# Two-layer graph attention on one core: x_bias a slot ahead in four buffers, and the two ends of the item list reordered

## The chip, the cores and the metric

One NeuronCore of one Trainium2 chip runs the whole program as a single launch. The metric is the device time in microseconds. Each time quoted is that of one execution or the median of several; the profile is of one further execution and gives times within its own span.

## The reference, cut to what matters

Input are 32 graphs of 256 nodes with 256 features (x, fp32) and 32 integer adjacency matrices of 256 x 256. Two layers of the same form run one after the other, the second on the output of the first:

```python
Q = x @ Wq;  K = x @ Wk;  V = x @ Wv
sc = einsum('bld,bmd->blm', Q, K) / sqrt(256)
sc = where(adj == 0, -inf, sc)
w = softmax(sc, axis=-1)
out = einsum('blm,bmd->bld', w, V)
y = x + out @ Wo + bo
x = (y - mean(y)) * rsqrt(var(y) + 1e-5) * gamma + beta
```

## The kernel before, in words

**Items and slots.** One graph in one layer is an item; there are 64. `ORDER` lists them: eight graphs of layer 0, two of layer 1, then by turns two of layer 0 and two of layer 1, and six of layer 1 at the end. Item k has the number n = k. Every engine runs a loop over slots k = 0 to 63 (`run_slots`), and in slot k it does pieces of several items: the scores of item k, the projection of item k+1 or k+2, the weighted average of item k-2, the layer norm of item k-3 and so on. Nothing schedules at run time. The order on each engine is the order in which its `slot` function is written, and semaphores tie the engines together: an engine stands still at a wait, with all that is behind it in its queue.

**One item on the engines.** Wq and Wk are combined into one matrix A, Wv and Wo into one matrix C, for each layer. Every fp32 operand of TensorE is split into a high half (ScalarE, fp32r) and a low half (the rest, VectorE or GpSimd), and a product is three matmuls: low x high, high x low, high x high. For an item:
- `xt_hi` (ScalarE) and `xt_lo` (GpSimd, but for the first graph): the halves of x transposed. Layer 0 reads x transposed from DRAM (`xt_in`).
- `ps_h` (TensorE): h = A times x transposed. Items 10 to 61 (`PAIRED`) come in pairs of one layer, n even and n+1; `project_pair` computes one half of the rows for both items of a pair in six matmuls of 512 columns. ScalarE and VectorE take the bank `ps_h` away as `hc_hi` and `hc_lo`, and the next projection waits until `hc_lo` is done (`wait_items(pe, h_lo_done, it, lag=1)`), as there is one bank.
- `ps_sv` (TensorE): scores and values together, in two row halves c = 0, 1 of six matmuls of 512 columns each. VectorE masks the scores and takes the row minimum (`mask_scores`), ScalarE takes the exponential into `prob` and copies the values to `v_hi`, VectorE makes `v_lo`.
- prob is transposed, by TensorE into the bank `ps_pt` and from there by ScalarE and VectorE to `pt_hi` and `pt_lo`; or, for the even items 8 to 56 (`BY_BLOCKS`), by VectorE in 32 x 32 blocks (`p_blocks`), a write to DRAM (`p_bounce`), four reads back (`p_mid`, shown as w_WvT or w_Wo), and then `pt_hi` by ScalarE and `pt_lo` by GpSimd.
- `ps_o` or `ps_xt` (TensorE): the average, two slots on. VectorE adds `x_bias` = x + bo (GpSimd) in place (`residual`, line 900), ScalarE squares, VectorE adds up the variance and centres, GpSimd takes the power (`rstd`), ScalarE scales (`normal`) and GpSimd adds beta: to `x_out` in layer 1, or to `x_mid` in layer 0.

**From layer 0 to layer 1.** `x_mid` (six buffers, shown by the names w_WqT, w_WkT, w_WvT, w_Wo of the weight buffers that they reuse) is transposed on the way to layer 1: `blocks_of_mid` (VectorE, line 958), a write to DRAM (`bounce`), four reads into `xt_mid` (SyncE's queue), then `xt_hi` and `xt_lo` of the layer-1 item. `block_slot(j)` says in which slot VectorE and SyncE do this for item j: one slot after `beta_slot(j)`, in which GpSimd adds beta; for items 54 and 55 (`prompt`) in the same slot. `x_first(n, k)` says whether the halves of x of item n are made at the start of the slot or, if false, after the other work of the slot (on GpSimd after add_beta, on ScalarE after the squares).

**Loads.** SyncE issues every transfer, in the order written. At the start stands a list of 26 loads; in slot k it then loads `xt_in` for the graph four ahead, once `xt_lo` of item k has freed the buffer, and `x_in` and `adj_in` once item k-2 has used theirs.

**GpSimd's slot.** In the order written: the low half of x if first, the low half of prob if by blocks, `bias_of_x(it, k)` of its own item k, `add_beta` of item k-4, the low half of x if not first, `rstd` of item k-3. `x_bias` has three buffers, so `bias_of_x` waits for the residual of item k-3 (`wait_items(pool, y_done, it, lag=3)`).

**The first pair.** Slot 9 (k = PAIRED.start - 1) computes both halves of the pair (10, 11). The half with `item(10)` is done at its usual place; the other, `project_pair(item(11), 1)`, is issued between the two row halves of the scores of item 9, and ScalarE and VectorE drain it between theirs.

## Time and profile before

| | us |
|---|---|
| median of 3 runs (408.83 to 409.29) | 409.04 |
| the profiled execution | 409.53 |
| its span | 407.7 |
| TensorE busy in the span | 389.1 (95%) |
| VectorE busy | 343.9 (84%) |
| ScalarE busy | 318.2 (78%) |
| GpSimd busy | 321.3 (79%) |

The span is what the profiler's rows cover; the execution's own time is 1.8 us longer, and the profiled execution was 0.5 us slower than the median. PE is TensorE, PEld its weight loads, DVE VectorE, ACT ScalarE, POOL GpSimd, SPq the queue that issues transfers. The page's clock row has a dip in only two places, at about 360 us and at the very end; elsewhere the granted clock is full.

### The profile page before, as it was taken

The numbers are of one execution on the slowest core, as the hardware profiler recorded it, in microseconds if no ns is written. First come the engines' busy times: TensorE is split into PE (matmuls) and PEld (weight loads), VectorE is DVE, ScalarE is ACT, GpSimd is POOL, SyncE is SP. The second block draws the span as 40 slices with busy tenths as digits, with TensorE's granted clock in tenths as the row PEclk, the third lists the DMA queues.
The fourth block names the chain that finished last, engine by engine and source line by source line (L and its number), as shares of the span: only waits on it lengthen the run. The fifth ranks groups of instructions, "written<-read, shape, count | busy, mean of one in ns | idle before, by whom it ended". The sixth has DMA issues, their size and how long they took to land. (4 is left out here: it accounts for less than half of the span.)

```text
span 407.7 us, 8347 instructions
## 1 busy us (share of the span) xinstructions
PE 389.1 (95%) x2206; PEld 339.8 (83%) x2206; DVE 343.9 (84%) x1229; ACT 318.2 (78%) x963; POOL 321.3 (79%) x286
## 2 busy tenths in 40 slices
PE   7989998899999999999999999999999999979992
PEld 7978997687888888888888888888888888868891
DVE  1548999798898979999898988899898998859897
ACT  3457768769988887879888897889888887858783
POOL 0636677788989888998989898998989898666682
PEclk9999999999999999999999999999999999989998
DMA  8983146455555646565656555566555352422122
GB/s 244 330 257 126 41 149 208 153 155 189 187 190 179 207 137 199 168 187 192 186 177 207 187 185 149 176 194 198 179 183 182 105 165 74 136 80 91 51 80 78
DMA packets 78975, 66.88 MB, mean 164 GB/s; under 512 B 6864, under 2 KB 71632, under 8 KB 78928
## 3 DMA queue, kind: packets, MB, share of 16 engines
q1 hardware_dynamic: 78928, 66.35, 51.6%
q8 instruction: 18, 0.29, 0.4%
q14 instruction: 29, 0.24, 0.2%
HBM read 42.99 MB, written 23.33 MB: 163 GB/s over the span
## 5 line engine op out<-in xcount | busy, mean ns | idle before, releaser
L777 ACT ACTIVATE prob<-ps_sv,neg_max 128x256 f32<-128x256 f32 x128 | 60.7, 474 | 53.7 <-DVE neg_max L886 53.6
L585 PE MATMUL ps_sv<-hc_hi,xt_lo 128*128 128x512 f32 x252 | 99.2, 394 | 0.0
L585 PE MATMUL ps_sv<-hc_lo,xt_hi 128*128 128x512 f32 x252 | 98.3, 390 | 0.0
L585 PE MATMUL ps_sv<-hc_hi,xt_hi 128*128 128x512 f32 x252 | 98.2, 390 | 0.0
L886 DVE CUSTOM_DVE_ANT_0 ps_sv<-ps_sv,mask 128x256 f32<-128x256 f32 x128 | 54.4, 426 | 17.2 <-PE ps_sv L585 17.0
L1039 POOL TENSOR_TENSOR xt_lo<-xt_in,xt_hi 128x512 fp32r<-128x512 f32 x31 | 40.4, 1303 | 32.1 <-ACT xt_hi L700 31.9
L738 ACT ACTIVATE normal<-centred,rstd 128x256 f32<-128x256 f32 x124 | 56.4, 509 | 5.6 <-POOL rstd L1083 5.6
L1036 POOL TENSOR_TENSOR xt_lo<-xt_mid,xt_hi 128x512 fp32r<-128x512 f32 x32 | 41.9, 1310 | 20.8 <-ACT xt_hi L696 20.8
L585 PEld LDWEIGHTS ps_sv<-hc_hi,xt_hi 128*128 128x128 f32 x252 | 47.4, 188 | 10.1
L585 PEld LDWEIGHTS ps_sv<-hc_hi,xt_lo 128*128 128x128 f32 x252 | 47.5, 189 | 9.8
L835 DVE TENSOR_TENSOR v_lo<-ps_sv,v_hi 128x512 fp32r<-128x512 f32 x64 | 43.2, 675 | 14.7 <-ACT v_hi L784 14.7
L585 PEld LDWEIGHTS ps_sv<-hc_lo,xt_hi 128*128 128x128 f32 x252 | 47.5, 189 | 9.7
L1083 POOL TENSOR_TENSOR rstd<-var_eps,minus_half 128x2 f32<-128x2 f32 x64 | 45.6, 714 | 6.7 <-DVE var_eps L852 6.7
L784 ACT ACTIVATE v_hi<-ps_sv 128x256 fp32r<-128x256 f32 x128 | 48.5, 379 | 0.0
L527 PE MATMUL ps_h<-xt_hi,a_lo 128*128 128x512 f32 x104 | 43.9, 422 | 4.6 <-POOL xt_lo L1036 2.4
L835 DVE TENSOR_TENSOR hc_lo<-ps_h,hc_hi 128x512 fp32r<-128x512 f32 x62 | 41.9, 675 | 6.7 <-ACT hc_hi L689 5.6
L1077 POOL TENSOR_TENSOR x_bias<-x_in,bo 128x512 f32<-128x512 f32 x32 | 42.0, 1314 | 5.4 <-DVE ps_xt L900 2.7
L1066 POOL TENSOR_TENSOR x_out<-normal,beta 128x512 f32<-128x512 f32 x30 | 38.8, 1296 | 3.5 <-ACT normal L738 3.5
L527 PE MATMUL ps_h<-xt_lo,a_hi 128*128 128x512 f32 x104 | 41.5, 399 | 0.0
L527 PE MATMUL ps_h<-xt_hi,a_hi 128*128 128x512 f32 x104 | 41.3, 397 | 0.0
L475 PE MATMUL ps_o<-v_hi,pt_lo 128*128 128x256 f32 x128 | 36.8, 287 | 2.2 <-DVE pt_lo L835 1.2
L689 ACT ACTIVATE hc_hi<-ps_h 128x512 fp32r<-128x512 f32 x62 | 36.8, 593 | 2.5 <-PE ps_h L475 1.5
(157 smaller groups left out, 1127.4 us busy)
## 6 DMA issues: line engine op xcount, KB each, us to landing
xt_in<-in_x_t_dram SPq DMA_DIRECT2D x32, 256.0 KB, 3.2
adj_in<-in_adj_dram SPq DMA_DIRECT2D x32, 256.0 KB, 4.1
x_in<-in_x_dram SPq DMA_DIRECT2D x32, 256.0 KB, 3.9
bounce<-blocks SPq DMA_DIRECT2D x32, 256.0 KB, 3.1
xt_mid<-bounce SPq DMA_DIRECT2D x128, 64.0 KB, 2.1
out_dram<-x_out SPq DMA_DIRECT2D x30, 256.0 KB, 2.4
p_bounce<-p_blocks SPq DMA_DIRECT2D x25, 256.0 KB, 2.1
w_WvT<-p_bounce SPq DMA_DIRECT2D x52, 64.0 KB, 2.0
```

The source lines that it names most:

```text
L527: last = nc.tensor.matmul(ps_h[:], a[it.layer][:, f, rows], xt[:, first:first + 2, f, :], start=(i == 0), stop=(i == len(terms) - 1))
L585: last = nc.tensor.matmul(ps_sv[it.n2][:, c, :, :], u[:, f, rows], h_and_c(w, k, f), start=(i == 0), stop=(i == len(terms) - 1))
L738: last = nc.scalar.activation(normal[it.n2][:, c, :], centred[it.n2][:, c, :], ACT.Identity, scale=rstd[it.n2][:, c:c + 1])
L777: last = nc.scalar.activation(prob[it.n2][:, c, :], ps_sv[it.n2][:, c, 0, :], ACT.Exp, scale=-1.0, bias=neg_max[it.n2][:, c:c + 1], accum_ ...
L784: last = nc.scalar.activation(v_hi[it.n3][:, c, :], ps_sv[it.n2][:, c, 1, :], ACT.Copy)
L835: nc.vector.tensor_tensor(dst, src, hi.bitcast(F32), ALU.subtract).then_inc(done, 1)
L886: nc.vector.tensor_tensor_reduce(out=ps_sv[it.n2][:, c, 0, :], in0=ps_sv[it.n2][:, c, 0, :], in1=mask[it.mask][:, c, :], scale=1.0, scalar ...
L1036: nc.gpsimd.tensor_tensor(by_block(xt_lo[it.n8]), of_blocks(xt_mid[it.b2]), by_block(xt_hi[it.n8]).bitcast(F32), ALU.subtract).then_inc(xt ...
L1039: nc.gpsimd.tensor_tensor(xt_lo[it.n8][:], xt_in[it.b4][:], xt_hi[it.n8][:].bitcast(F32), ALU.subtract).then_inc(xt_lo_done, 1)
L1066: nc.gpsimd.tensor_tensor(x_out[it.b2][:], normal[it.n2][:], per_row(beta[1]), ALU.add).then_inc(out_done, 1)
L1077: nc.gpsimd.tensor_tensor(x_bias[it.n3][:], src[:], per_row(bo[it.layer]), ALU.add).then_inc(x_bias_done, 1)
L1083: nc.gpsimd.tensor_tensor(rstd[it.n2][:], var_eps[it.n2][:], minus_half[:], ALU.pow).then_inc(rstd_done, 1)
```

## The change

Six edits:
- `x_bias` has four buffers, and from item 4 on GpSimd forms the x_bias of item k+1 at the end of slot k, ahead of the low half of x, instead of that of item k in the middle of slot k. It then waits for the residual of item k-3 (lag 4).
- `xt_in` for graphs 4 and 5 is loaded from within the first list instead of in slots 0 and 1, and `adj_in` 3 stands ahead of `x_in` 2.
- `QUICK`, items 0 to 3, 50 and 51 (graphs 0 to 3, 28 and 29 of layer 0): GpSimd adds beta first, `block_slot` is one slot earlier, and VectorE makes the blocks after centring instead of before the mask.
- `x_first` is true for every item from 14 on, so for layer-1 items 60, 61 and 63 too.
- The second half of the first pair goes to the bank `ps_pt`, after all scores of item 9, and is drained after the v halves; `turn` of item 9 waits for that.
- `combine_weights(1, 1)`, C of layer 1, goes behind the scores of item 3, and its halves behind the v halves.

The diff, without the passages that only rename n3 to n4:

```diff
     EXTRA = 59
+    AHEAD = range(4, ITEMS)
     BEFORE_LAST_X = (POS[0, B - 2], POS[0, B - 1])
+    QUICK = (0, 1, 2, 3, POS[0, B - 4], POS[0, B - 3])
+    BESIDE = PAIRED.start + 1
     BY_BLOCKS = [k for k in range(8, 58) if k % 2 == 0]
...
 
-        return beta_slot(j) if prompt(j) else beta_slot(j) + 1
+        return beta_slot(j) if prompt(j) or j in QUICK else beta_slot(j) + 1
 
...
 
-        return ORDER[n][0] == 0 or 14 <= n < 60 or n == PAIRED.stop
+        return ORDER[n][0] == 0 or n >= 14
 
...
         pt_lo = sb("pt_lo", [P, LC, L], F32R)
-        x_bias = [sb(f"x_bias{i}", [P, LC, D]) for i in range(3)]
+        x_bias = [sb(f"x_bias{i}", [P, LC, D]) for i in range(4)]
         y = [sb(f"y{i}", [P, LC, D]) for i in range(2)]
...
                 return ps_sv[1][:, :, 0, :]
+            if k == BESIDE:
+                return ps_pt[:]
             return ps_xt[:] if k == 1 else ps_h[:]
...
 
+            def load_next_xt(it):
+
+                wait_items(sp, xt_lo_done, it)
+                load(xt_in[it.b4], xt_rows[it.b + 4], xt_loaded[it.b4])
+
             load_weight(0, "WqT", qk_loaded)
...
             load_adj(2)
+            load_next_xt(item(0))
             load_weight(1, "WvT", vo_loaded)
             load_weight(1, "Wo", vo_loaded)
-            load_x(2)
             load_adj(3)
+            load_x(2)
+            load_next_xt(item(1))
             load_x(3)
...
                 it, old = item(k), item(k - 2)
-                if it.layer == 0 and ORDER[k][1] + 4 < B:
-                    wait_items(sp, xt_lo_done, it)
-                    load(xt_in[it.b4], xt_rows[it.b + 4], xt_loaded[it.b4])
+                if k > 1 and it.layer == 0 and ORDER[k][1] + 4 < B:
+                    load_next_xt(it)
                 if old is not None and old.layer == 0 and ORDER[k - 2][1] + 4 < B:
...
                 wait_items(pe, xt_lo_done, it, lag=r - 1)
-                wait_items(pe, h_lo_done, it, lag=1)
+                if it.n == BESIDE:
+                    pe.wait_ge(pt_lo_done, TURNS[BESIDE - 4])
+                else:
+                    wait_items(pe, h_lo_done, it, lag=2 if it.n == BESIDE + 1 else 1)
                 rows, first = slice(r * P, (r + 1) * P), it.n8 - r
...
                 for i, (a, xt, f) in enumerate(terms):
-                    last = nc.tensor.matmul(ps_h[:], a[it.layer][:, f, rows], xt[:, first:first + 2, f, :],
+                    last = nc.tensor.matmul(h_bank(it.n), a[it.layer][:, f, rows], xt[:, first:first + 2, f, :],
                                             start=(i == 0), stop=(i == len(terms) - 1))
...
                     last.then_inc(sv_psum[c], 1)
-                    if k == PAIRED.start - 1 and c == 0:
-                        project_pair(item(PAIRED.start + 1), 1)
 
...
                 elif it.n > 0:
+                    if it.n == BESIDE - 2:
+                        wait_items(pe, h_lo_done, item(BESIDE))
                     pe.wait_ge(pt_lo_done, TURNS[it.n] - 1)
...
                         turn(old)
-                if k == 3:
-                    combine_weights(1, 1)
                 if k > 0:
...
                     first_values()
+                if k == 3:
+                    combine_weights(1, 1)
+                if k == PAIRED.start - 1:
+                    project_pair(item(BESIDE), 1)
                 for old in turned(k):
...
                 if k in PAIRED:
-                    high_half(it, h_psum, hc_hi[h_set(k)][:, it.n2, 0:2, :], ps_h[:], h_hi_done)
+                    high_half(it, h_psum, hc_hi[h_set(k)][:, it.n2, 0:2, :], h_bank(k), h_hi_done)
                 else:
...
                     split_a()
-                if k == 3:
-                    split_c(1)
                 for c in range(LC):
...
                     last = nc.scalar.activation(v_hi[it.n3][:, c, :], ps_sv[it.n2][:, c, 1, :], ACT.Copy)
-                    if k == PAIRED.start - 1 and c == 0:
-                        high_half_of_h(item(PAIRED.start + 1), PAIRED.start + 1)
                 last.then_inc(v_hi_done, 1)
+                if k == 3:
+                    split_c(1)
+                if k == PAIRED.start - 1:
+                    high_half_of_h(item(BESIDE), BESIDE)
                 if k == LAST:
...
                 if k in PAIRED:
-                    low_half(it, h_hi_done, hc_lo[h_set(k)][:, it.n2, 0:2, :], ps_h[:],
+                    low_half(it, h_hi_done, hc_lo[h_set(k)][:, it.n2, 0:2, :], h_bank(k),
                              hc_hi[h_set(k)][:, it.n2, 0:2, :], h_lo_done)
...
                 for mid in mid_blocks(k):
-                    blocks_of_mid(mid)
+                    if mid.n not in QUICK:
+                        blocks_of_mid(mid)
                 if it.layer == 0 and k > 0:
...
                 mask_scores(it, 0)
-                if k == PAIRED.start - 1:
-                    low_half_of_h(item(PAIRED.start + 1), PAIRED.start + 1)
                 for old in summed(k):
...
                     split_a()
-                if k == 3:
-                    split_c(1)
+                for mid in mid_blocks(k):
+                    if mid.n in QUICK:
+                        blocks_of_mid(mid)
                 if by_blocks(it):
...
                 low_half(it, v_hi_done, v_lo[it.n3][:], ps_sv[it.n2][:, :, 1, :], v_hi[it.n3][:], v_lo_done)
+                if k == 3:
+                    split_c(1)
+                if k == PAIRED.start - 1:
+                    low_half_of_h(item(BESIDE), BESIDE)
 
...
                     pool.wait_ge(mid_done, it.b + 1)
-                wait_items(pool, y_done, it, lag=3)
+                wait_items(pool, y_done, it, lag=4)
                 src = x_in[it.b4] if it.layer == 0 else x_mid[it.b6]
-                nc.gpsimd.tensor_tensor(x_bias[it.n3][:], src[:], per_row(bo[it.layer]),
+                nc.gpsimd.tensor_tensor(x_bias[it.n4][:], src[:], per_row(bo[it.layer]),
                                         ALU.add).then_inc(x_bias_done, 1)
...
                 for old in at(beta_slot, k):
-                    if prompt(old.n):
+                    if prompt(old.n) or old.n in QUICK:
                         add_beta(old)
-                bias_of_x(it, k)
+                if k < AHEAD.start:
+                    bias_of_x(it, k)
                 for old in at(beta_slot, k):
-                    if not prompt(old.n):
+                    if not prompt(old.n) and old.n not in QUICK:
                         add_beta(old)
...
                     deviation(old)
+                if k + 1 in AHEAD:
+                    bias_of_x(item(k + 1), k)
 ```

Where the instructions stand. The first load list on SyncE's queue, from the load of adj_in 1 on, before:

```order
L360 DMA adj_in1<-in_adj_dram 128x2x256
L360 DMA xt_in3<-in_x_t_dram 128x2x256
L360 DMA x_in1<-in_x_dram 128x2x256
L360 DMA adj_in2<-in_adj_dram 128x2x256
L360 DMA w_WvT1<-in_L1_WvT_dram 128x2x256
L360 DMA w_Wo1<-in_L1_Wo_dram 128x2x256
L360 DMA x_in2<-in_x_dram 128x2x256
L360 DMA adj_in3<-in_adj_dram 128x2x256
L360 DMA x_in3<-in_x_dram 128x2x256
```

The same stretch now:

```order
L365 DMA adj_in1<-in_adj_dram 128x2x256
L365 DMA xt_in3<-in_x_t_dram 128x2x256
L365 DMA x_in1<-in_x_dram 128x2x256
L365 DMA adj_in2<-in_adj_dram 128x2x256
L365 DMA xt_in0<-in_x_t_dram 128x2x256
L365 DMA w_WvT1<-in_L1_WvT_dram 128x2x256
L365 DMA w_Wo1<-in_L1_Wo_dram 128x2x256
L365 DMA adj_in3<-in_adj_dram 128x2x256
L365 DMA x_in2<-in_x_dram 128x2x256
L365 DMA xt_in1<-in_x_t_dram 128x2x256
L365 DMA x_in3<-in_x_dram 128x2x256
```

xt_in0 and xt_in1 here are the loads of graphs 4 and 5 into the buffers of graphs 0 and 1. They stood behind the loads of bo, gamma and beta of layer 1, as the first two of three in a row.

VectorE from the end of slot 4 (centring of item 1) into slot 5, before; blocks<-w_WqT is x_mid of graph 0:

```order
L863 SCALAR_TENSOR_TENSOR centred<-ps_xt,neg_mean,gamma 128x256 x2
L835 TENSOR_TENSOR v_lo<-ps_sv,v_hi 128x512
L900 SCALAR_TENSOR_TENSOR ps_o,y_sum<-ps_o,row_inv,x_bias 128x256 x2
L910 TENSOR_SCALAR neg_mean<-y_sum 128x1 x2
L880 RECIPROCAL row_inv<-row_sum 128x2
L835 TENSOR_TENSOR pt_lo<-ps_pt,pt_hi 128x512
L958 STREAM_TRANSPOSE blocks<-w_WqT 128x4x4x32
L979 TENSOR_SCALAR mask<-adj_in 128x512
```

The same stretch now:

```order
L879 SCALAR_TENSOR_TENSOR centred<-ps_xt,neg_mean,gamma 128x256 x2
L978 STREAM_TRANSPOSE blocks<-w_WqT 128x4x4x32
L851 TENSOR_TENSOR v_lo<-ps_sv,v_hi 128x512
L916 SCALAR_TENSOR_TENSOR ps_o,y_sum<-ps_o,row_inv,x_bias 128x256 x2
L926 TENSOR_SCALAR neg_mean<-y_sum 128x1 x2
L896 RECIPROCAL row_inv<-row_sum 128x2
L851 TENSOR_TENSOR pt_lo<-ps_pt,pt_hi 128x512
L999 TENSOR_SCALAR mask<-adj_in 128x512
```

The transposition in blocks moved up past five groups, to the front of v_lo; for graphs 1 to 3, 28 and 29 it moved in the same way.

GpSimd in a slot of layer 1 with prob by blocks in the middle of the list, before:

```order
L1083 TENSOR_TENSOR rstd<-var_eps,minus_half 128x2
L1036 TENSOR_TENSOR xt_lo<-xt_mid,xt_hi 128x2x2x128
L1045 TENSOR_TENSOR pt_lo<-w_Wo,pt_hi 128x2x2x128
L1077 TENSOR_TENSOR x_bias<-w_WqT,bo 128x512
L1066 TENSOR_TENSOR x_out<-normal,beta 128x512
L1083 TENSOR_TENSOR rstd<-var_eps,minus_half 128x2
```

The same stretch now:

```order
L1103 TENSOR_TENSOR rstd<-var_eps,minus_half 128x2
L1097 TENSOR_TENSOR x_bias<-w_WqT,bo 128x512
L1056 TENSOR_TENSOR xt_lo<-xt_mid,xt_hi 128x2x2x128
L1065 TENSOR_TENSOR pt_lo<-w_Wo,pt_hi 128x2x2x128
L1086 TENSOR_TENSOR x_out<-normal,beta 128x512
L1103 TENSOR_TENSOR rstd<-var_eps,minus_half 128x2
```

x_bias moved from behind the low halves of x and prob to their front, in this and in every slot from 4 on.

## Rows read from the trace of the kernel before

**Rows 1.** Stretches, us: length, busy PE, PEld, DVE, ACT, POOL; clock, DMA, GB/s.
```profile
36.00:59.00 23.00, 23.00 (x157) 21.23 (x156) 21.69 (x73) 17.73 (x54) 14.53 (x14) 1.00 0.28 86
59.00:105.00 46.00, 42.02 (x235) 35.98 (x234) 41.11 (x138) 35.59 (x109) 37.37 (x34) 1.00 0.55 174
105.00:325.00 220.00, 219.86 (x1220) 191.54 (x1219) 196.46 (x724) 187.25 (x570) 197.17 (x171) 1.00 0.58 180
...
361.00:364.00 3.00, 3.00 (x9) 2.40 (x8) 1.25 (x8) 2.10 (x5) 1.55 (x2) 0.55 0.00 0
364.00:366.00 2.00, 2.00 (x10) 1.62 (x10) 1.00 (x2) 0.78 (x4) 2.00 (x2) 1.00 0.00 0
...
242.80:265.84 23.04, 23.04 (x130) 20.14 (x129) 20.60 (x77) 19.79 (x62) 20.75 (x19) 1.00 0.55 171
```

**Rows 2.** Timeline of PE, its waits: start, us, line, operation, [idle before, releaser].
```profile
25.88 0.39 PE L585 MATMUL ps_sv<-hc_hi,xt_hi 128*128 128x512 f32 x1
27.45 0.39 PE L475 MATMUL ps_o<-v_hi,pt_lo 128*128 128x256 f32 x1 [1.19 <-DVE pt_lo L835]
...
31.28 0.89 PE L499 MATMUL ps_sv<-w_Wo,w_WvT 128*128 128x256 f32 x3 [0.27 <-DVE v_lo L835]
...
63.14 0.39 PE L475 MATMUL ps_h<-xt_hi,a_lo 128*128 128x256 f32 x1 [1.05 <-POOL xt_lo L1036]
...
73.83 0.47 PE L527 MATMUL ps_h<-xt_hi,a_lo 128*128 128x512 f32 x1 [1.63 <-DVE hc_lo L835]
...
90.36 0.47 PE L527 MATMUL ps_h<-xt_hi,a_lo 128*128 128x512 f32 x1 [0.57 <-DVE hc_lo L835]
...
95.44 0.39 PE L475 MATMUL ps_o<-v_hi,pt_lo 128*128 128x256 f32 x1 [0.73 <-POOL pt_lo L1045]
...
360.31 0.80 PE L527 MATMUL ps_h<-xt_hi,a_lo 128*128 128x512 f32 x1 [2.44 <-POOL xt_lo L1036]
...
386.88 0.39 PE L475 MATMUL ps_h<-xt_hi,a_lo 128*128 128x256 f32 x1 [0.64 <-POOL xt_lo L1036]
```

**Rows 3.** Timeline of ACT: high halves of x that waited for a transfer.
```profile
25.55 0.63 ACT L700 ACTIVATE xt_hi<-xt_in 128x512 fp32r<-128x512 f32 x1 [2.50 <-DMA xt_in<-in_x_t_dram]
...
61.11 0.63 ACT L696 ACTIVATE xt_hi<-xt_mid 128x512 fp32r<-128x512 f32 x1 [1.38 <-DMA xt_mid<-bounce]
...
351.21 0.63 ACT L696 ACTIVATE xt_hi<-xt_mid 128x512 fp32r<-128x512 f32 x1 [1.16 <-DMA xt_mid<-bounce]
...
358.29 0.63 ACT L696 ACTIVATE xt_hi<-xt_mid 128x512 fp32r<-128x512 f32 x1 [1.72 <-DMA xt_mid<-bounce]
```

**Rows 4.** Timeline of SyncE's queue: issues of the transfers that these waited for.
```profile
10.97 0.69 SPq L360 DMA_DIRECT2D w_WvT<-in_L_WvT_dram  x1
...
17.56 1.75 SPq L360 DMA_DIRECT2D xt_in<-in_x_t_dram  x3
...
354.71 1.93 SPq L432 DMA_DIRECT2D xt_mid<-bounce  x4
```

**Rows 5.** Timeline of DVE.
```profile
49.71 0.69 DVE L835 TENSOR_TENSOR v_lo<-ps_sv,v_hi 128x512 fp32r<-128x512 f32 x1 [0.33 <-ACT v_hi L784]
...
76.57 0.69 DVE L835 TENSOR_TENSOR hc_lo<-ps_h,hc_hi 128x512 fp32r<-128x512 f32 x1 [2.48 <-ACT hc_hi L689]
...
88.09 1.52 DVE L979 TENSOR_SCALAR mask<-adj_in 128x512 bf16<-128x512 int32 x1
...
266.83 0.41 DVE L979 TENSOR_SCALAR mask<-adj_in 128x512 bf16<-128x512 int32 x1
...
365.00 0.71 DVE L958 STREAM_TRANSPOSE blocks<-w_WqT 128x512 f32<-128x512 f32 x1 [2.72 <-POOL w_WqT L1061]
```

**Rows 6.** Timeline of POOL.
```profile
58.57 1.29 POOL L1077 TENSOR_TENSOR x_bias<-x_in,bo 128x512 f32<-128x512 f32 x1 [2.48 <-DVE ps_o L900]
...
88.03 1.30 POOL L1061 TENSOR_TENSOR w_WkT<-normal,beta 128x512 f32<-128x512 f32 x1
...
277.55 1.30 POOL L1036 TENSOR_TENSOR xt_lo<-xt_mid,xt_hi 128x512 fp32r<-128x512 f32 x1 [1.35 <-ACT xt_hi L696]
```

More of the change, by code:

```diff
@@ L44, with __init__ @@
 class Item:
-    def __init__(self, layer, n, b, n2, n3, n8, b2, b4, b6, round, mask, out_due):
+    def __init__(self, layer, n, b, n2, n3, n4, n8, b2, b4, b6, round, mask, out_due):
         self.layer, self.n, self.b = layer, n, b
-        self.n2, self.n3, self.n8 = n2, n3, n8
+        self.n2, self.n3, self.n4, self.n8 = n2, n3, n4, n8
         self.b2, self.b4, self.b6, self.round = b2, b4, b6, round
@@ L87, in item @@
         return Item(layer, n=k, b=b, n2=k % 2, n8=k % 8, b4=b % 4,
-                    n3=k % 3, b2=b % 2, b6=b % 6, round=b // 4, mask=b % 8, out_due=b // 2 * DMA)
+                    n3=k % 3, n4=k % 4, b2=b % 2, b6=b % 6, round=b // 4, mask=b % 8, out_due=b // 2 * DMA)
     def wait_items(eng, sem, it, lag=0):
@@ L394, in _ @@
             load_adj(2)
+            load_next_xt(item(0))
             load_weight(1, "WvT", vo_loaded)
             load_weight(1, "Wo", vo_loaded)
+            load_adj(3)
             load_x(2)
-            load_adj(3)
+            load_next_xt(item(1))
             load_x(3)
@@ L900, in residual @@
                     last = nc.vector.scalar_tensor_tensor(y_of(k, it)[:, c, :], o_bank(k)[:, c, :],
-                                                          row_inv[it.n2][:, c:c + 1], x_bias[it.n3][:, c, :],
+                                                          row_inv[it.n2][:, c:c + 1], x_bias[it.n4][:, c, :],
                                                           ALU.mult, ALU.add, accum_out=y_sum[it.n2][:, c:c + 1])
@@ L1000, in _ @@
                 nc.vector.scalar_tensor_tensor(y[end.n2][:, c, :], last_o[c], row_inv[end.n2][:, c:c + 1],
-                                               x_bias[end.n3][:, c, :], ALU.mult, ALU.add,
+                                               x_bias[end.n4][:, c, :], ALU.mult, ALU.add,
                                                accum_out=y_sum[end.n2][:, c:c + 1]).then_inc(y_done, 1)
```

## The prediction

> **What bounds the kernel now.** I read the busy time by stretches first. From 105 to 325 us TensorE is busy for 219.86 of 220.00 us, and a cycle of four slots in it, 242.80 to 265.84, is full (23.04 of 23.04) while VectorE has 20.60, ScalarE 19.79 and GpSimd 20.75 [rows 1]. So more than half of the span can get no shorter by an engine that waits less: no matmul is taken away. What can be won are TensorE's own waits, so I took its timeline next. There are eight that the change could touch: 1.19, 0.27, 1.05, 1.63, 0.57, 0.73, 2.44 and 0.64 us, 8.52 us in all [rows 2]. Behind the longest the granted clock is 0.55 from 361 to 364, the lower of the two levels, 1.2 GHz: 9 matmuls take 3.00 us where the next stretch at full clock does 10 in 2.00 [rows 1]. Nine would take 1.8 there, so 1.2 us go, and with the 0.7 us from 360.31 to 361 at the same half rate I estimate 1.4. Third I read, for each wait, what its releaser had waited for: transfers in four cases on ScalarE [rows 3], their issue on SyncE's queue [rows 4], VectorE [rows 5] and GpSimd [rows 6].
>
> **Loads at the start.** The wait of 1.19 is for pt_lo, which follows pt_hi on ScalarE, and that stands behind xt_hi at 25.55, which had waited 2.50 for xt_in of graph 4 [rows 3]. Its load was issued at 17.56 as the first of three [rows 4], so it landed 8.0 us later. It now stands where the load of w_WvT stood, 10.97 [rows 4]; with the same 8.0 it lands at 19.0, and ScalarE was free for it at 25.55 - 2.50 = 23.05. Five other transfers move back by one or two places; their readers (C of layer 1 at 31.28, x_bias of graph 2) come later than 24 us. Gain 1.19, between 0 (if it lands after 25.5) and 1.19. The wait of 0.27 is combine_weights for v_lo, and behind the scores nothing makes it wait: 0.27. The drain of C that moves with it has the average and the next projection in front of the scores that need it. Together 1.46.
>
> **First x_mid.** The wait of 1.05 is for xt_lo of item 9, behind xt_hi at 61.11, which waited 1.38 for xt_mid [rows 2, 3]. The block transposition now stands in front of v_lo, where VectorE waited 0.33 for ScalarE anyway [rows 5], and so costs about half of its 0.7 us; the whole chain to DRAM and back starts nearly 3 us earlier. GpSimd also has x_bias out of its way there, for which it had waited 2.48 and worked 1.29 at 58.57 [rows 6]. Both together are more than 1.05: gain 1.05, between 0 and 1.05.
>
> **First pair in two banks.** The wait of 1.63 is for hc_lo to free ps_h in the middle of the scores. It goes, since ps_pt is free as soon as pt_lo of item 7 is done. What is late next: the scores of item 10 need the halves of that second bank. Between stand an average (12 matmuls of 256 columns) and half a pair (6 of 512), by the 10 in 2.00 us about 1.2 us each, 2.4 in all; the halves take 0.6 and 0.69 (a hc_lo in [rows 5]), 1.3. Gain 1.63, between 0 and 1.63.
>
> **The next two waits.** That of 0.57 at 90.36 is for hc_lo behind the mask at 88.09, which took 1.52 where one at 266.83 takes 0.41 [rows 2, 5]: GpSimd was writing w_WkT from 88.03 to 89.33 [rows 6]. That of 0.73 at 95.44 is for GpSimd's pt_lo and follows from it. VectorE was behind there: at 76.57 it had stood 2.48 for the first pair's hc_hi [rows 5], which now comes behind v_lo. With it in time a long mask no longer reaches TensorE. But x_bias now stands ahead of xt_lo and pt_lo, 1.3 us of GpSimd's time, in a place where TensorE comes earlier than before; I charge 0.3 for the first slot with prob by blocks. Gain 1.30 - 0.30 = 1.0, between 0 and 1.30.
>
> **x_bias ahead in the middle of the list.** In a slot like that at 277.55 GpSimd stood idle for 1.35 before xt_lo [rows 6], as long as an x_bias, 1.29. So it fills the idle time, pt_lo comes when it came, and TensorE was full there: 0 us. Bounds: nothing to gain but the 0.14 us of rows 1 (220.00 - 219.86); the loss is the last rival below.
>
> **Last x_mid.** The wait of 2.44 at 360.31 is for xt_lo of item 61, behind xt_hi at 358.29, which waited 1.72 for xt_mid, read back at 354.71; the one before, at 351.21, had waited 1.16 [rows 2 to 4]. With the blocks, the write and the reads in the slot before, and xt_hi at the start of its slot, both go, and TensorE could come forward by 2.44 + 1.4 = 3.8. But what stands behind ScalarE comes forward by 1.16 + 1.72 = 2.9 only, and that includes x_mid of graph 30: VectorE waited 2.72 for it at 365.00 [rows 5], and its place did not change. I take 2.9, between 2.44 and 3.8; less, down to 0, if the reads of prob by blocks, which now stand behind those of xt_mid in SyncE's queue, come late for item 54.
>
> **Item 63.** The wait of 0.64 at 386.88 is for xt_lo of item 63 [rows 2], whose data had landed; it only stood late in its slot. Now first: 0.6, between 0 and 0.64. The end after 399 us is not touched.
>
> **Sum.** 1.46 + 1.05 + 1.63 + 1.0 + 2.9 + 0.6 = 8.6 us. The span goes from 407.7 to 399.1, the profiled execution from 409.5 to 400.9. That execution lies 0.5 above the median of 409.04, so I forecast 400.4 for the median.
>
> **Rival 1, VectorE takes over in the first 105 us.** In 59 to 105 it is busy 41.11 of 46.00 us [rows 1]. Take TensorE's 1.05 + 1.63 + 1.30 = 3.98 out, and 42.0 are left for 41.1. From 36 to 59 it was busy 94% (21.69 of 23.00), in the steady cycle 89% (20.60 of 23.04). If it can't do better than 94%, the stretch needs 43.7 and 1.7 us come back; at 89% it needs 46 and all 4 do. Time 402.1 to 404.4, in the middle 403.3. Against it: part of its busy time is the long mask, 1.1 us too much each time, and the blocks fill its waits for v_hi.
>
> **Rival 2, no wait takes the place of those removed.** Then the 0.3 and the 0.9 that I charged come too, and with each wait also the slower start of the first matmul behind it (0.47 us at 73.83, where 0.39 stands at 25.88 without a wait [rows 2]), about 0.1 each: 8.6 + 1.2 + 1 = 10.8, 398.2.
>
> **Rival 3, transfers still late.** SyncE's queue is in order and waits for each write before it reads back. If the reads of prob by blocks or of xt_mid come late in the last slots, the 2.9 shrinks to 0 to 1: 402.3 to 403.3; if also the load at the start is late, 405.
>
> **Rival 4, slower: x_bias takes away the idle time that kept the masks free.** The mask at 266.83 ran in 0.41 because it met GpSimd between two operations; the one at 88.09 met a whole one, and lost 1.1 [rows 5, 6]. Two masks stand in each cycle of four slots, and VectorE has 23.04 - 20.60 = 2.44 us idle there [rows 1]; two full collisions take 2.2. At 88 us one cost TensorE 0.57 + 0.73 = 1.30. In some ten cycles from 105 to 335 us one such loss in each is 13 us, less 8.6: 413.4. It decides from 8.6 / 10 = 0.86 us per cycle on. Against it: ScalarE's xt_hi, not GpSimd, sets when xt_lo starts there, so what the mask meets stays the same. The Trainium skill, GPSIMD Engine Reference, Key points, says that GpSimd shares its SBUF interfaces with VectorE and contends with its instructions in a 2-port perf mode or with two SBUF inputs; by that rule a fuller GpSimd costs VectorE, and the 1.52 of the mask agrees.
>
> **Chances.** Forecast 400.4 (its own range 398.9 to 401.9): 0.50. Rival 1: 0.23. Rival 2: 0.13. Rival 3: 0.07. Rival 4: 0.05. The gains and losses just cancel: 0.02. A difference of 0.2% (0.8 us) is about what a measurement tells from none. Faster 0.93, same 0.02, slower 0.05. The range takes in rivals 1 and 2: 398.0 to 404.5.
>
> **What would show it.** In the profile of the changed kernel: no xt_hi on ScalarE that waits over 0.5 us for xt_in of graph 4 or for xt_mid of graphs 1 and 29; the six matmuls of the first pair in ps_pt without a wait; the mean clock 1.00 at 350 to 370 us; the cycle in the middle still 23.04. Rival 1 would show TensorE waits for hc_lo, pt_lo or v_lo before 105 us; rival 3 a wait for pt_lo in slots 56 to 58; rival 4 masks of 1.5 us and a cycle over 23.9. A new wait of about 0.9 near the transposition of item 59 would show the step on x_mid of graph 30 right. The forecast is wrong if any of the eight waits stays though its transfer landed in time.

## The result and the profile after

The changed kernel takes 405.52 us (median of 9 runs, 404.57 to 407.66) against 408.85 (median of 9, 408.05 to 410.32) of the kernel before: 3.3 us less between the medians, ratio 0.9927 with a 95% interval of 0.9909 to 0.9944. It is faster, but 5.1 us slower than forecast and outside the range. The profiled execution spans 403.3 us where that of before spans 407.7; of its 4.4 us the medians show 3.3, because before's profiled run lay 0.7 above its median and this one 0.4 below.

First the stretches, which answer to [rows 1]:

```profile
59.00:105.00 46.00, 41.60 (x230) 35.46 (x228) 36.65 (x132) 35.11 (x106) 36.72 (x33) 1.00 0.55 175
105.00:325.00 220.00, 219.80 (x1220) 191.19 (x1219) 196.89 (x724) 187.23 (x569) 195.49 (x172) 1.00 0.58 179
70.00:82.00 12.00, 8.61 (x49) 7.01 (x48) 6.71 (x25) 7.33 (x23) 7.85 (x8) 1.00 0.50 165
...
242.80:265.84 23.04, 23.04 (x129) 20.13 (x128) 20.60 (x77) 19.78 (x62) 20.64 (x19) 1.00 0.55 173
```

The middle is what it was. But between 70 and 82 us TensorE is busy for only 8.61 of 12.00, and VectorE, ScalarE and GpSimd are idle there too, each by over 4 us: nobody is overloaded, everybody waits. TensorE's timeline shows for what. Seven of the eight waits of [rows 2] are gone. The eighth, 0.73 us in front of the average of item 10, is still there with 1.01 (the third row), and four others have come:

```profile
73.25 0.50 PE L541 MATMUL ps_h<-xt_hi,a_lo 128*128 128x512 f32 x1 [0.75 <-POOL xt_lo L1056]
...
80.35 0.39 PE L486 MATMUL ps_o<-v_hi,pt_lo 128*128 128x256 f32 x1 [2.64 <-POOL pt_lo L1065]
...
93.14 0.39 PE L486 MATMUL ps_o<-v_hi,pt_lo 128*128 128x256 f32 x1 [1.01 <-POOL pt_lo L1065]
...
368.75 0.66 PE L470 MATMUL ps_h<-ident,prob 128*128 128x128 f32 x4 [0.78 <-ACT prob L791]
...
386.77 0.39 PE L486 MATMUL ps_xt<-v_hi,pt_lo 128*128 128x256 f32 x1 [1.03 <-DVE pt_lo L851]
```

Each item's average is the same work in both kernels. Its first matmul is a milestone, and the difference between its starts is how far TensorE of the changed kernel is ahead there (us; the starts are read from the two timelines):

| average of item | before | after | ahead | won or lost since the line above |
|---|---|---|---|---|
| 5 | 60.06 | 57.52 | 2.54 | +2.54 loads, combine_weights, 0.37 of it an earlier first matmul |
| 6 | 67.42 | 63.57 | 3.85 | +1.31 first x_mid |
| 7 | 76.67 | 70.91 | 5.76 | +1.91 first pair |
| 8 | 82.22 | 80.35 | 1.87 | -3.89 |
| 10 | 95.44 | 93.14 | 2.30 | +0.43 |
| 49 | 321.04 | 318.82 | 2.22 | -0.08 the middle |
| 55 | 356.24 | 354.41 | 1.83 | -0.39 |
| 56 | 366.11 | 359.95 | 6.16 | +4.33 last x_mid, with the slow clock |
| 58 | 377.15 | 372.00 | 5.15 | -1.01 transposition of item 59 |
| 62 | 396.24 | 391.76 | 4.48 | -0.67 item 63 |

TensorE was 5.76 us ahead at 71 us, more than forecast, and lost 3.89 of it in one slot. The chain behind the wait of 2.64, backwards on four engines of the changed kernel: GpSimd's pt_lo of item 8 waited for ScalarE, that for the transfer of prob, and that was read back late. The fences show, in this order, GpSimd, ScalarE and SyncE's queue (start, duration, line, what it writes and reads).

```profile
79.03 1.26 POOL L1065 TENSOR_TENSOR pt_lo<-w_WvT,pt_hi 128x512 fp32r<-128x512 f32 x1 [2.65 <-ACT pt_hi L729]
```
```profile
71.21 0.63 ACT L712 ACTIVATE xt_hi<-xt_mid 128x512 fp32r<-128x512 f32 x1 [2.15 <-DMA xt_mid<-bounce]
...
78.32 0.63 ACT L729 ACTIVATE pt_hi<-w_WvT 128x512 fp32r<-128x512 f32 x1 [3.22 <-DMA w_WvT<-p_bounce]
```
```profile
62.70 0.47 SPq L427 DMA_DIRECT2D bounce<-blocks  x1
67.17 1.75 SPq L443 DMA_DIRECT2D xt_mid<-bounce  x4
...
69.96 0.47 SPq L433 DMA_DIRECT2D p_bounce<-p_blocks  x1
73.57 1.75 SPq L449 DMA_DIRECT2D w_WvT<-p_bounce  x4
```

VectorE had prob in blocks from 64.91 + 0.70 = 65.61 on:

```profile
64.91 0.70 DVE L978 STREAM_TRANSPOSE p_blocks<-prob 128x512 f32<-128x512 f32 x1
```

The write of it went out at 69.96, 4.35 us later. SyncE stood in between at the four reads of graph 3's x_mid, in slot 7: they wait until the write of 62.70 has landed, 4.47 us, and are ahead of the write of slot 8 in the queue. Before, the same queue had graph 3 a slot later, behind the write of prob:

```profile
67.55 0.47 SPq L416 DMA_DIRECT2D bounce<-blocks  x1
70.18 0.34 SPq L422 DMA_DIRECT2D p_bounce<-p_blocks  x1
71.16 0.83 SPq L432 DMA_DIRECT2D xt_mid<-bounce  x2
...
73.25 1.73 SPq L438 DMA_DIRECT2D w_WvT<-p_bounce  x4
```

So TensorE came 5.76 us earlier to its average of item 7, and the reads of prob of item 8 came 0.32 later than before (73.57 against 73.25). That is the wait of 2.64. The other part of the 3.89 is the wait of 0.75 at 73.25 for `xt_lo` of a layer-1 item, and the last 0.5 lies around the two waits (the first matmul behind each takes 0.50 and 0.39, where such a one without a wait takes 0.39 and 0.28). The 0.75 is a transfer too: xt_hi at 71.21 stood 2.15 for the reads of graph 3's x_mid, which landed 4.04 us after their issue at 67.17.

The 1.01 in front of item 10 also has a new cause. Before, pt_hi of item 10 waited for no transfer; now it does, for reads issued at 87.64, only 0.32 earlier than before:

```profile
91.11 0.63 ACT L729 ACTIVATE pt_hi<-w_Wo 128x512 fp32r<-128x512 f32 x1 [0.94 <-DMA w_Wo<-p_bounce]
```
```profile
87.64 1.88 SPq L449 DMA_DIRECT2D w_Wo<-p_bounce  x4
```

### The profile page after: what moved, and what is told of

Same layout as the page of the kernel before. It is cut to its first block and busy times, and to the rows that moved or that the text cites. A ratio compares the mean times of both kernels' runs of the same rounds, so it can differ in the third digit from the quotient of the medians.

```text
span 403.3 us, 8346 instructions
## 1 busy us (share of the span) xinstructions
PE 386.6 (96%) x2206; PEld 337.9 (84%) x2206; DVE 342.1 (85%) x1229; ACT 318.4 (79%) x963; POOL 320.1 (79%) x286
## 5 line engine op out<-in xcount | busy, mean ns | idle before, releaser
L791 ACT ACTIVATE prob<-ps_sv,neg_max 128x256 f32<-128x256 f32 x128 | 60.7, 474 | 53.0 <-DVE neg_max L902 53.0
L1103 POOL TENSOR_TENSOR rstd<-var_eps,minus_half 128x2 f32<-128x2 f32 x64 | 45.1, 704 | 32.3 <-DVE var_eps L868 32.0
L851 DVE TENSOR_TENSOR v_lo<-ps_sv,v_hi 128x512 fp32r<-128x512 f32 x64 | 43.0, 672 | 13.8 <-ACT v_hi L798 13.8
L851 DVE TENSOR_TENSOR hc_lo<-ps_h,hc_hi 128x512 fp32r<-128x512 f32 x61 | 41.3, 677 | 8.7 <-ACT hc_hi L705 7.5
L1056 POOL TENSOR_TENSOR xt_lo<-xt_mid,xt_hi 128x512 fp32r<-128x512 f32 x32 | 41.4, 1293 | 5.5 <-ACT xt_hi L712 4.3
L541 PE MATMUL ps_h<-xt_hi,a_lo 128*128 128x512 f32 x102 | 42.4, 416 | 0.7 <-POOL xt_lo L1056 0.7
L1086 POOL TENSOR_TENSOR x_out<-normal,beta 128x512 f32<-128x512 f32 x30 | 39.0, 1299 | 4.4 <-ACT normal L754 4.2
L1097 POOL TENSOR_TENSOR x_bias<-x_in,bo 128x512 f32<-128x512 f32 x32 | 41.8, 1307 | 0.1
L486 PE MATMUL ps_o<-v_hi,pt_lo 128*128 128x256 f32 x128 | 36.9, 288 | 4.2 <-POOL pt_lo L1065 4.1
L541 PE MATMUL ps_h<-xt_lo,a_hi 128*128 128x512 f32 x102 | 40.3, 395 | 0.0
L541 PE MATMUL ps_h<-xt_hi,a_hi 128*128 128x512 f32 x102 | 40.0, 392 | 0.0
```

What stands on the lines that cost most here:

```text
L541: last = nc.tensor.matmul(h_bank(it.n), a[it.layer][:, f, rows], xt[:, first:first + 2, f, :], start=(i == 0), stop=(i == len(terms) - 1))
L791: last = nc.scalar.activation(prob[it.n2][:, c, :], ps_sv[it.n2][:, c, 0, :], ACT.Exp, scale=-1.0, bias=neg_max[it.n2][:, c:c + 1], accum_ ...
L851: nc.vector.tensor_tensor(dst, src, hi.bitcast(F32), ALU.subtract).then_inc(done, 1)
L1056: nc.gpsimd.tensor_tensor(by_block(xt_lo[it.n8]), of_blocks(xt_mid[it.b2]), by_block(xt_hi[it.n8]).bitcast(F32), ALU.subtract).then_inc(xt ...
L1086: nc.gpsimd.tensor_tensor(x_out[it.b2][:], normal[it.n2][:], per_row(beta[1]), ALU.add).then_inc(out_done, 1)
L1097: nc.gpsimd.tensor_tensor(x_bias[it.n4][:], src[:], per_row(bo[it.layer]), ALU.add).then_inc(x_bias_done, 1)
```

## The experiments

Ratios are to the kernel before, run beside it on the same chip, with their 95% intervals. The "lead" is the column "ahead" of the table above. "The base" is the changed kernel with the reads of graph 3 behind the write, the first experiment. Spans of equal kernels differ by up to 3 us from run to run, so where a step of 1 us is in question I read it between two milestones of one trace.

**SyncE alone.** The reads of graph 3 one slot later, behind the write of prob of item 8:

```
-  at(lambda j: max(block_slot(j), POS[1, ORDER[j][1]] - 7), k)
+  at(lambda j: max(block_slot(j) + (j == 3), POS[1, ORDER[j][1]] - 7), k)
```

> SyncE alone is changed: the four reads of graph 3's transposed x_mid are issued one slot later, behind the write of prob of item 8 instead of ahead of it. Theory (SyncE's queue in order): the write goes out at about 65.8 us instead of 69.96, pt_hi of item 8 no longer waits 3.22 for its transfer, TensorE's wait of 2.64 at 80.35 falls below 0.5, and the span is 2.0 to 2.8 us shorter than the changed kernel's, about 403.0 for the median. Rival (x_bias ahead, or a VectorE that is short of time, sets pt_lo of item 8): the wait stays over 1.5 us and the time at 405.5. Second rival: the 2.64 goes, but the stretch loses as much elsewhere before 105 us (VectorE is the bound there): 404.5 to 405.5.

400.22 us, ratio 0.9816 (0.979 to 0.9841). The write is issued at 66.12, 0.03 after its blocks are there, the reads at 69.02; pt_hi no longer waits, and the average starts without a wait:

```profile
66.12 0.34 SPq L433 DMA_DIRECT2D p_bounce<-p_blocks  x1
67.02 1.81 SPq L443 DMA_DIRECT2D xt_mid<-bounce  x4
69.02 1.73 SPq L449 DMA_DIRECT2D w_WvT<-p_bounce  x4
```
```profile
74.30 0.64 ACT L729 ACTIVATE pt_hi<-w_WvT 128x512 fp32r<-128x512 f32 x1
```
```profile
77.24 0.38 PE L486 MATMUL ps_o<-v_hi,pt_lo 128*128 128x256 f32 x1
```

From item 7 to item 10 the changed kernel loses 3.46 of its lead and this one wins 0.80: 4.3 us for the order of four reads. Three more traces in which these reads stand ahead of the write (the runs with x_bias in its own slot, with only the last x_mid late, and with x_bias of the last two items in their own slots) lose 3.64, 3.05 and 3.21 there. The 4.3 is more than I expected, since the wait of 0.75 goes too and that of 1.01 falls to 0.34. The 0.75 I can't put down to the order alone: the reads of graph 3 were issued at nearly the same time (67.02 against 67.17) but landed 0.67 earlier, and TensorE came 0.48 later. The result is the one of the theory, and of neither rival: GpSimd's program was not touched, and VectorE kept up, busy 41.29 of 46.00 from 59 to 105 us.

**The same cause from the other side.** The changed kernel with x_mid of graphs 0 to 3 turned as late as before, SyncE untouched:

```
-    QUICK = (0, 1, 2, 3, POS[0, B - 4], POS[0, B - 3])
+    QUICK = (POS[0, B - 4], POS[0, B - 3])
```

> The changed kernel with x_mid of graphs 0 to 3 turned in the slots of before (the last two stay early), SyncE's reads as they were. Theory (the reads of graph 3 in slot 7 held back the write of prob of item 8): with the turn of graph 3 a slot later its reads stand behind that write by themselves, TensorE's wait of 2.64 for pt_lo of item 8 goes although nothing on GpSimd is changed, and about 1 us comes back as a wait for xt_lo of item 9: ratio to the kernel before 0.984 to 0.986, 401.5 to 402.3. Rival (the early turn only gains): 406.5 to 407, ratio 0.995.

402.75 us, 0.9854 (0.9834 to 0.9874). The reads of graph 3 fall behind the write by themselves, and the wait of 2.64 is 0.20; at item 6 the lead grows by 0.54 instead of 1.31, with a wait of 0.49 for xt_lo of item 9, and the wait of 0.75 for xt_lo is now 1.13, at 74.97. So in the changed kernel the early turn, which wins 0.8 at its own place, costs more than it wins, 2.8 us in the medians, by what it does to the queue. With the queue in order, as in the base, the early turn is worth 2.3 us by item 10 (lead 6.08 against 3.79).

**x_bias in its own slot.** Once in the changed kernel, once with the reads of graph 3 behind the write:

```
-    AHEAD = range(4, ITEMS)
+    AHEAD = ()
-                if k < AHEAD.start:
+                if k not in AHEAD:
```

> The changed kernel with x_bias in its own slot everywhere, still in four buffers. Theory (x_bias ahead is worth nothing in the middle and costs at the end): the middle from 105 to 325 us stays full for TensorE, the wait of 1.03 at 386.77 goes, and the wait of 2.64 for item 8 stays, since it is a transfer; about 404.5 to 405.5. Rival (x_bias ahead is what delays pt_lo in slot 10): the 2.64 and the 1.01 go too, and the time is 402 to 403. Second rival (x_bias ahead is what made the gain): 407 to 409.

405.69 us, 0.9943 (0.9926 to 0.9961), against 0.9927 (0.9909 to 0.9944): no difference that can be told, and the 2.64 (now 2.39) and the 1.01 are still there. x_bias ahead did not make them. The wait of 1.03 near the end did not go either (1.04); that part of the theory was wrong.

> The kernel whose reads of graph 3 stand behind the write of prob of item 8 (0.9816 of before), with every x_bias in its own slot, in four buffers. Theory (x_bias ahead is worth nothing from 105 us on and lets pt_lo of item 10 start earlier at best): within 0.5 us, ratio 0.980 to 0.983. Rival (x_bias ahead is needed once the transfers are on time): 1 to 2.5 us slower, ratio 0.984 to 0.988.

401.56 us, 0.9823 (0.9795 to 0.9851), not apart from 0.9816. The trace says a little more: from item 7 to 11 this kernel loses 0.44 of its lead, with waits of 0.46, 0.19 and 0.75, where the one with x_bias ahead wins 0.81. So ahead is worth about 1.2 us in that stretch once the transfers are on time, and nothing in the middle (from item 11 to 49 the lead falls from 5.62 to 5.10 here, from 6.09 to 5.64 in the base).

**First pair in one bank again**, with the reads of graph 3 behind the write:

```
-            if k == BESIDE:
-                return ps_pt[:]
+                    if k == PAIRED.start - 1 and c == 0:
+                        project_pair(item(PAIRED.start + 1), 1)
```

> The kernel whose reads of graph 3 stand behind the write of prob of item 8 (0.9816 of before), with the first pair's two halves in one bank again. Theory: the wait for hc_lo in the middle of the scores of slot 9 comes back, 1.5 to 1.7 us, and VectorE's and GpSimd's waits behind it with up to 1.3: ratio 0.985 to 0.989. Rival (only VectorE bounds that stretch): under 0.5 us, ratio under 0.983.

401.76 us, 0.9832 (0.9802 to 0.9862). The wait for hc_lo is back with 0.95, not 1.63; from item 6 to 7 the lead grows by 0.69 instead of 1.91. The second bank is worth 1.2 us there, less than its old wait; another 0.2 behind it, up to item 10, is less than such traces differ by (0.80 to 1.33 from item 7 to 10 in six runs with the two banks, x_bias ahead and the reads behind the write). The medians can't tell this run from the base: their intervals overlap.

**The loads at the start** in the old order, on the same base:

```
-            load_next_xt(item(0))
             load_weight(1, "WvT", vo_loaded)
...
             load_vectors(1)
+            load_next_xt(item(0))
```

> The kernel whose reads of graph 3 stand behind the write of prob of item 8, with the loads at the start in the order of before. Theory: the wait of 1.2 at about 27.5 us comes back whole, since TensorE is full from there to 72 us; ratio 0.984 to 0.986, and no other wait changes. Rival (the time comes back in front of the first pair, as a shorter wait there): under 0.4 us, ratio under 0.983.

401.16 us, 0.9831 (0.9795 to 0.9868). The wait for pt_lo is back with 0.67 at 26.83 (1.19 before). The lead at item 5 is 1.15 where the base has 2.06: 0.9 us, and at item 11 it is still 0.9. Behind that the distance between the two traces shrinks, to 0.5 at item 37 and nothing at the last milestone, and the intervals of the two ratios overlap. So the 0.9 is shown up to item 11; what of it reaches the end is not.

**The last x_mid.** First only the turn of graphs 28 and 29 put back, in the changed kernel:

```
-    QUICK = (0, 1, 2, 3, POS[0, B - 4], POS[0, B - 3])
+    QUICK = (0, 1, 2, 3)
```

> The changed kernel with x_mid of graphs 28 and 29 turned in the slot it was turned in before the change. Theory (that part is worth the wait of 2.44 and the slow clock behind it, less the 0.9 in front of the transposition of item 59): 2.5 to 3.2 us slower, about 408.3, with the wait of about 2.4 for xt_lo of item 61 and a granted clock of about 0.55 behind it. Rival (part of it comes back by later waits, 1.03 at 386.77 above all): 1.5 to 2.0 us slower, about 407.3.

413.01 us, 1.0133 (1.0107 to 1.0158), 5 us slower than the kernel before and far outside what the theory or its rival gave. ScalarE's timeline in it:

```profile
348.22 0.63 ACT L712 ACTIVATE xt_hi<-xt_mid 128x512 fp32r<-128x512 f32 x1 [3.90 <-DMA xt_mid<-bounce]
...
358.30 0.63 ACT L712 ACTIVATE xt_hi<-xt_mid 128x512 fp32r<-128x512 f32 x1 [4.94 <-DMA xt_mid<-bounce]
```

In the changed kernel x of items 60 and 61 is split first in its slot. With the data not there yet, ScalarE stands for it with pt_hi and hc_hi behind, and TensorE waits 3.98 at 351.56. I had undone one half of two edits that need each other. So both were put back, with the reads of graph 3 behind the write:

```
-    QUICK = (0, 1, 2, 3, POS[0, B - 4], POS[0, B - 3])
+    QUICK = (0, 1, 2, 3)
-        return ORDER[n][0] == 0 or n >= 14
+        return ORDER[n][0] == 0 or 14 <= n < 60 or n >= 62
```

> The kernel whose reads of graph 3 stand behind the write of prob of item 8 (0.9816 of before), with x_mid of graphs 28 and 29 turned in the slots of before, and x of items 60 and 61 split as late in their slots as before. Theory (the 4.0 and 4.9 that ScalarE stood still for x_mid in the run with only the turn undone came from the early split of items 60 and 61): no pt_hi is held up, the wait of about 2.4 for xt_lo of item 61 and the lower clock behind it come back, 2.5 to 3.8 us slower: ratio 0.988 to 0.991. Rival (the late turn alone makes that stall, wherever the split stands): 6 to 8 us slower, ratio 0.996 to 1.001.

403.48 us, 0.9885 (0.9852 to 0.9919). The wait of 3.98 is gone and one of 2.28 for xt_lo is back:

```profile
353.46 0.50 PE L541 MATMUL ps_h<-xt_hi,a_lo 128*128 128x512 f32 x1 [2.28 <-POOL xt_lo L1056]
```

From item 55 to 58 the lead grows by 0.32 here, by 3.16 in the base: 2.8 us for the last x_mid. In this execution the granted clock stayed 1.00 behind the wait.

**Item 63 and the wait of 1.03.** VectorE and GpSimd of the changed kernel around 382 us:

```profile
380.06 3.74 DVE L879 SCALAR_TENSOR_TENSOR centred<-y,neg_mean,gamma 128x256 f32<-128x256 f32 x4
383.73 0.68 DVE L851 TENSOR_TENSOR v_lo<-ps_sv,v_hi 128x512 fp32r<-128x512 f32 x1
```
```profile
380.54 1.56 POOL L1097 TENSOR_TENSOR x_bias<-w_WqT,bo 128x512 f32<-128x512 f32 x1
382.05 1.47 POOL L1086 TENSOR_TENSOR x_out<-normal,beta 128x512 f32<-128x512 f32 x1
```

Four centrings take 3.74 us, and v_lo, ScalarE's normal, hc_hi, pt_hi and VectorE's pt_lo stand behind them. First try, x_bias of items 62 and 63 back in their own slots (`AHEAD = range(4, 62)`):

> The changed kernel with x_bias of items 62 and 63 alone back in their own slots. Theory (GpSimd's x_bias at 380.5 and x_out at 382.1 stretch the two-input centring of VectorE to 1.5 us a piece, and pt_lo follows late): TensorE's wait of 1.03 at 386.77 falls to under 0.3, about 404.7. Rival (x_out alone is enough, or x_bias meets another operation of VectorE in its new place): no change, 405.5.

404.28 us, 0.9911 (0.9887 to 0.9934), which overlaps the changed kernel's; the wait is still 1.04. GpSimd had the same x_bias at the same place, since its own slot begins there: the edit moved nothing in time. It tested the name of the slot, not the collision. Second try, GpSimd held back, with the reads of graph 3 behind the write:

```
+                if k == 61:
+                    wait_items(pool, v_lo_done, item(61))
                 if k + 1 in AHEAD:
                     bias_of_x(item(k + 1), k)
```

> The kernel whose reads of graph 3 stand behind the write of prob of item 8 (0.9816 of before), with one wait more: GpSimd's x_bias of item 62, and so the x_out behind it, starts only when VectorE has done v_lo of item 61. Theory (GpSimd and VectorE hold each other up in the four centrings at 376 us, 3.74 where four alone would take 1.8): the four take under 2.1, and TensorE's wait of 1.04 at 382.72 falls under 0.3: ratio 0.979, about 0.9 us less. Rival (v_hi or the order on VectorE sets it): the wait stays above 0.7.

398.91 us, 0.9763 (0.974 to 0.9787). The same four centrings, and GpSimd behind them:

```profile
374.85 1.67 DVE L879 SCALAR_TENSOR_TENSOR centred<-y,neg_mean,gamma 128x256 f32<-128x256 f32 x4
376.44 0.68 DVE L851 TENSOR_TENSOR v_lo<-ps_sv,v_hi 128x512 fp32r<-128x512 f32 x1
```
```profile
377.20 1.30 POOL L1097 TENSOR_TENSOR x_bias<-w_WqT,bo 128x512 f32<-128x512 f32 x1 [1.83 <-DVE v_lo L851]
378.46 1.31 POOL L1086 TENSOR_TENSOR x_out<-normal,beta 128x512 f32<-128x512 f32 x1
```

1.67 us instead of 3.74, and TensorE has no wait between 375 and 385. One wait more on GpSimd makes the kernel faster, by 1.3 us between the medians. The two kernels' centrings one by one: the first two in the changed kernel take 0.48 each, as all four do here. The third starts at 380.86 and ends at 382.38, 0.28 after x_bias; the fourth ends at 383.80, 0.28 after x_out. Then item 63 split late, without and with that hold:

```
-        return ORDER[n][0] == 0 or n >= 14
+        return ORDER[n][0] == 0 or 14 <= n < 63
```

> The kernel whose reads of graph 3 stand behind the write of prob of item 8, with x of item 63 split as late in its slot as before. Theory (the gain forecast for item 63 was hidden by the centrings that VectorE and GpSimd stretch to 3.74 us): TensorE's wait for xt_lo of item 63 comes back with about 0.6, the wait of 1.04 for pt_lo at 382.7 shrinks by as much, and the span changes by less than 0.3 us: ratio 0.980 to 0.983. Rival (it was gained): 0.6 us slower, ratio 0.983 to 0.985.

399.87 us, 0.9803 (0.9764 to 0.9841).

> The same, with GpSimd's x_bias of item 62 held back until VectorE has done v_lo of item 61 (0.9763 of before with item 63 early). Theory: with the centrings out of the way the late split of item 63 costs its 0.6 us: ratio 0.977 to 0.979, with a wait of about 0.6 for xt_lo of item 63. Rival: no change, 0.9763.

400.51 us, 0.9808 (0.9777 to 0.9839). Intervals of these four overlap in part; the leads won from item 58 to 62 tell them apart:

| | GpSimd free | GpSimd held |
|---|---|---|
| item 63 late | +0.02 | -0.01 |
| item 63 early | -0.65 | +0.90 |

The early split alone loses 0.65 against the late one, and with the hold it wins 0.9. With it late, the wait of 0.63 for xt_lo of item 63 stands again at 376.96 and the one for pt_lo is gone altogether, not only shorter: GpSimd is busy with xt_lo when the centrings start, and x_bias comes behind them, at 378.49. The four centrings then take 2.69, and 2.69 is also what they took in the kernel before. That is more than "hidden", which was my theory for this run. The time of the last one is 1.6 us above that of the held kernel where I expected 0.6; 0.9 is this corner of the table, the rest of it arose before 105 us and in the middle (lead 6.13 at item 37 against 7.02) and is not explained by the edit.

## Why the prediction missed

**The step that failed is "The next two waits".** It gave +1.0 us and measured -3.46 (lead 5.76 at item 7, 2.30 at item 10). It took VectorE's mask and GpSimd's x_bias as what was late there, and charged 0.3. It never asked when prob of item 8 comes back from DRAM. None of [rows 2 to 6] waits for it, and in ScalarE's timeline of the kernel before pt_hi of item 8 has no wait:

```profile
79.86 0.62 ACT L713 ACTIVATE pt_hi<-w_WvT 128x512 fp32r<-128x512 f32 x1
```

But it ran 6.6 us after its reads were issued at 73.25, and TensorE was to come over 4 us earlier, while the step "First x_mid" had just moved four other reads ahead of that write, in a queue that I had described as in order. The rows of SyncE's queue before would have told: 3.6 us from the write of graph 3 to its reads, 1.8 for their issue, 1.0 for two loads, then the write of prob and 3.1 us to its reads, 9.5 in all. From the write at 62.70 I estimate 72.2 by that sum, 1 us earlier than the 73.25 of before where TensorE was to come over 4 us earlier; it was 73.57. The mechanism stood in rival 3, with the right queue but in the last slots, at 0.07; its sentence "waits for each write before it reads back" is what happened in slot 7. The experiment on SyncE's order gives back 4.3 us by the milestones, 4.5 by the two ratios and 5.3 between medians taken at different times. Its time, 400.22, lies at the forecast of 400.4, but that is in part luck: its lead at the last milestone, 8.54, meets the 8.6 of the sum because the loads (+0.6) and most other steps gave more than forecast where item 63 gave 1.25 less.

**Item 63.** Forecast +0.6, measured -0.67: I took the wait away and did not look what was next. The next one was VectorE behind the centrings, and the early split itself moved x_bias into them. The 2 x 2 table shows both. The prediction had that mechanism too (rival 4 and its rule), but only for the masks in the middle. The Trainium skill, SBUF — State Buffer, section "SBUF: two separate sides", calls the port pair of VectorE and GpSimd an exclusive lock that a VectorE operation with two SBUF inputs and a GpSimd operation that reads SBUF hold in turn, so that the second of them stands still. The trace agrees: the third and the fourth centring end 0.28 us after x_bias and x_out, and the four take 3.74 against 1.67.

**The other steps held in direction, most by a little more than forecast.** Loads and combine_weights: 1.46 forecast, 2.54 measured less 0.37 for the earlier first matmul, 2.17; the loads alone 0.9, and the 0.7 above the forecast is not traced. First x_mid: 1.05, measured 1.31, and 0.8 when undone. First pair: 1.63, measured 1.91, and 1.2 when undone, with the 0.2 behind it. The middle: 0, measured -0.08, the cycle 23.04 as before, and no mask over 0.76 us there in either kernel, so rival 4 is out. Last x_mid: 2.9, measured 4.33 - 1.01 = 3.32, and 2.8 when undone together with the split; the wait of 0.78 at the transposition of item 59 is the one that was announced, and the clock from 350 to 370 is 1.00 throughout where it was 0.55 from 361 to 364. Between items 49 and 55 0.39 was lost, with a wait of 0.30 for pt_lo, which I had at 0 and have not traced. Two counts of the prediction were off without effect: seven transfers, not five, moved back by one or two places in the load list, and an average or half a pair takes about 1.4 us, not 1.2.

**Rival 1** gave 403.3 with VectorE as the bound in the first 105 us. The size lay nearer to the result than my forecast, but the cause is refuted: with one order changed on SyncE the stretch runs with TensorE busy for 45.53 of 46.00 and VectorE for 41.29. Rival 2 is refuted by the waits that took the place of those removed.

Still open: why the traces differ by 0.5 us or so in the middle (leads that grow by 0.6 from item 11 to 49 in the held kernel and fall by 0.4 in its base). They do so in a few slots only. From item 19 to 23 the kernel before takes 23.68 us, the changed one 23.75 and the held one 23.04, and from item 37 to 39 the base takes 11.90 and those three 11.52. In five of the traces a wait of 0.20 to 0.34 for GpSimd's pt_lo stands at such a place; what makes it late there is not traced.

## What to carry to other kernels

When TensorE is to come x us earlier, every transfer that it depends on must be issued x us earlier as well; go through the issuing queue one entry at a time, above all where a read back waits for its own write and the next write stands behind it. After a removed wait, price the second latest input of the same instruction, also where its row shows no wait today. And undo edits in the groups in which they need each other: one half put back alone measured 7.5 us between the medians, 8.4 by the ratios, for a part that is worth 2.8.

## What the runs showed that was not expected

- The trip of one block tile through DRAM by SyncE took from the issue of the write to that of the reads, in five pairs of rows above, 2.9 to 4.5 us (66.12 to 69.02, 62.70 to 67.17), and in the changed kernel another 4.75 to pt_hi (73.57 to 78.32). The Trainium skill, DMA: Bandwidth & Descriptors, section "Anatomy of one DMA — SWDGE (gpsimd) path", fits 2.0 us, most of it the wait for the receipt, plus the bytes at 436 GB/s; for 256 KB that gives an estimate of 2.6 us. These writes were issued by SyncE and not by GpSimd, ran beside other transfers, and took longer.
- A wait does not decide alone whether the clock falls. Behind 2.44 us at 360.31 in the kernel before it was 0.55 [rows 1, 2]; behind 2.64 at 80.35 in the changed kernel it was 1.00, and behind 2.92 at 80.02, in the run with only the late turn put back, 0.59 (82 to 85 us, second fence). Nor is it the longer wait that makes it fall: behind 2.39 at 79.45, in the run with x_bias in its own slot, it was 0.54 (80 to 83 us).

```profile
82.00:85.00 3.00, 3.00 (x17) 2.54 (x16) 2.97 (x11) 3.00 (x9) 3.00 (x4) 1.00 0.65 209
```
```profile
82.00:85.00 3.00, 3.00 (x12) 2.52 (x11) 2.97 (x11) 1.74 (x4) 2.91 (x3) 0.59 0.76 252
```

- Two engines that met in two pairs of operations lost 2.07 us on VectorE's side (3.74 - 1.67) and only 0.4 on GpSimd's (1.56 + 1.47 against 1.30 + 1.31).
